# A mixture of experts that sums its output rows in DRAM by an adding DMA per block

## Chip, cores and metric

The kernel runs on one core of one Trainium2 chip. The metric is device time in microseconds; the profile is of one execution, and its times count from the start of its span.

## What is computed

1,024 tokens of 512 features pass four residual parts: a recurrent attention over a context (64 steps), a first mixture of experts, a plain attention, and a second mixture. The change touches the two mixtures alone:

```python
# first: 16 experts of inner size 256, four per token
scores = jax.nn.sigmoid(x @ gate_w.T) + bias
topk_w, topk_idx = jax.lax.top_k(scores, TOPK)
topk_w = topk_w / (jnp.sum(topk_w, axis=-1, keepdims=True) + 1e-20)
cw = jnp.sum(jax.nn.one_hot(topk_idx, E) * topk_w[..., None], axis=1)
z = jax.nn.silu(g) * u                       # g, u: x times each expert's weights
out = jnp.einsum('eti,ehi->th', z * cw.T[:, :, None], Wd)
out = out + jax.nn.silu(x @ Sg.T) * (x @ Su.T) @ Sd.T     # shared expert
# second: 16 experts of inner size 128, two per token by softmax, shared size 512
x = x + jnp.tanh(g_ffn[m]) * out
```

## The kernel before

Tokens lie in eight tiles of 128 (`NT`). The residual is `xres`, the normalized rows are `hid` and `hidT` (transposed), all in SBUF. Waits and semaphores are written by hand; each engine has one program in order. TensorE, VectorE (`v`), ScalarE (`c`), GpSimd (`g`) and SyncE (`sp`, with a DMA queue) run side by side. `m` is 0 for the first mixture (f0) and 1 for the second (f1).

A mixture goes like this. SyncE loads the shared expert's weights and stores the normalized rows to DRAM (`hd`, L360). VectorE's `route` takes the top 4 or 2 experts of every token and sorts all pairs of token and expert into blocks of 128 rows of one expert: 47 blocks in f0, 31 in f1 (`NB`, an upper bound; spare blocks work on row 0). Its result is `tli`, the token of every place of every block (L737, `list_rdy`), which TensorE makes by one-hot products, and tables of the expert (`eli`, `ebi`), the weight slot and the weights needed (`need`).

Then come the blocks. For each, GpSimd gathers 128 rows of `hd` into one of two buffers `xg` (L894), and a step behind lets TensorE through to the weights (`weights_there`, L889 to 890). TensorE transposes (`turn`, L1282), ScalarE copies (`turned`, L1014), TensorE multiplies by the expert's two weight matrices (`inner`, L1295, and `outer`, L1310) with a gate on ScalarE (L1018) and VectorE (L748, L751) and a turn of z (L1302, L755) between them. ScalarE takes the result to `ob` (L1023) and stores it to `y_d` in DRAM, block after block (L1025). SyncE loads the experts' weights into three (f0) or four (f1) slots as they come free; those after the first wait until the second gather has landed (L378).

`combine` follows: GpSimd gathers, for every tile, the four or two rows of `y_d` of every token (L904), and VectorE multiplies each by its weight `wk` and adds it to `xres` (L786). In f0 it then takes the statistics of the next layer norm (L416), in f1 the tiles are stored to the output (L391).

The shared expert is computed in steps, one for each tile and half: 8 in f0, 16 in f1. A step is `sh_in` (L1229), a gate (L1008, L601, L602), `sh_turn` (L1238), a copy (L598), `sh_out` (L1246) and the addition to `xres` (L608). TensorE and VectorE both run `sh_step`/`shared_step` at fixed places: the first `early` steps in `route`, the rest in the late stage with `combine`. `early` is 0 in f0 and 8 in f1.

Of the kernel before, what the change touches and what calls it, by code (L numbers as in the profile page):

```python
# [7 lines left out]
ALU = mybir.AluOpType  # L8
# [8 lines left out]
P = 128  # L17
# [14 lines left out]
E = 16  # L32
# [36 lines left out]
MOES = [Moe("f0", 256, 4, 1, 0, 3), Moe("f1", 128, 2, 2, 8, 4)]  # L69
# [3 lines left out]
def constants():  # L73

    p = np.arange(P)
    cols = {
        "ident": np.eye(P),
        "tcount": np.broadcast_to(np.arange(T)[None, :], (P, T)),
        "half": np.full((P, 2 * NT), -0.5),
        "spread": np.concatenate([np.eye(B), np.eye(B) * (np.arange(B) % 2 == 0), np.eye(B), np.eye(B) * (np.arange(B) % 2 == 1)], 1),  # L80
        "ones": np.ones((P, P)),
        "before": (p[:, None] < p[None, :]),
        "iota": np.broadcast_to(p[None, :], (P, P)),
        "tokid": p[:, None] + P * np.arange(NT)[None, :],
        "tri": np.broadcast_to((np.arange(E)[None, :] < np.arange(E)[:, None]).reshape(1, E * E), (P, E * E)),
        "gmask": 0.25 * (p[:, None] // HD == np.arange(G)[None, :]),
        "vmask": (p[:, None] // T == (np.arange(P)[None, :] // HD) % 2),
    }
    where, parts, at = {}, [], 0
    for name, c in cols.items():  # L90
        c = np.asarray(c, np.float32)
        if c.shape[0] < P:
            c = np.concatenate([c, np.zeros((P - c.shape[0], c.shape[1]), np.float32)], 0)
        where[name] = (at, c.shape[1])
        parts.append(c)
        at += c.shape[1]
    return np.ascontiguousarray(np.concatenate(parts, 1)), where


def build(nc, a, out):  # L100
    _, where = constants()
    with ExitStack() as ctx:
# [58 lines left out]
        work = sb("work", [P, 6, H])  # L161
        ctxw = work[:, :, :].rearrange("p c n -> p (c n)")[:, 0:8 * NG].rearrange("p (j n) -> p j n", j=8)
# [47 lines left out]
        xg = [work[:, i, :] for i in range(2)]  # L210
        xgT = [work[:, 2 + i, :].rearrange("p (c t) -> p c t", c=HC) for i in range(2)]
# [4 lines left out]
        ob = [work[:, 4 + i, :] for i in range(2)]  # L216
        lgT = ob
        NYG = 6
        yrow = [hid[:, i, :] for i in range(NYG)]
# [28 lines left out]
        wk = sb("wk", [P, NT, KM])  # L248
        NBH = NS * NBM
# [20 lines left out]
        tli = sb("tli", [P, NBM], I32)  # L270
        halfg = sb("halfg", [P, 4])
        hd = [nc.dram_tensor(f"hid_d{m}", [NTOK, H], F32).ap() for m in range(2)]
        yd = [nc.dram_tensor(f"y_d{m}", [mo.NB * P, H], F32).ap() for m, mo in enumerate(MOES)]

# [27 lines left out]
        qk_rdy v_rdy as_mm  smx_rdy am_rdy aexp_rdy at_mm aT_rdy ao_mm ao_used attb_mm att_x exp_in""".split()  # L302
        for mo in MOES:
            names += [f"{mo.tag}_{n}" for n in """hid_st logit_mm  act_done route_oh pos_mm  place_rdy low_rdy hot_mm w_ok w_use
            list_rdy eb_rdy w_in0 w_in1 w_in2 w_in3 xg_in0 xg_in1 xt_mm xt_rdy h_mm th_rdy  z_rdy zt_mm zt_rdy o_mm ob_rdy ob_st0 ob_st1
            sw_in sh_mm sh_th sh_z sh_zt sh_ztr sh_o sh_x yg_in0 yg_in1 yg_in2 yg_in3 yg_in4 yg_in5 yg_used""".split() if n != f"w_in{mo.R}"]
# [16 lines left out]
        def _(sp):  # L323
# [20 lines left out]

            def mixture(m):
# [49 lines left out]
        def _(v):  # L395
# [29 lines left out]
            def layernorm_apply(n):  # L425

                v.wait_ge(s["rstd_rdy"], n)
                if n >= 3:
                    v.wait_ge(s["f0_hid_st"], 16 * NT)
# [182 lines left out]
            def route(m):  # L612
# [38 lines left out]
                link(v.tensor_scalar(winv[:, :], winv[:, :], g_ffn, None, ALU.mult))  # L651
                link(v.tensor_tensor(wk[:, :, 0:K], top8[:, :, 0:K], winv[:, :].unsqueeze(2).broadcast_to([P, NT, K]), ALU.mult))
                shared_step(m, 1)
# [83 lines left out]
                v.tensor_copy(tli[:, 0:NB], bank[6][:, 0:NB]).then_inc(q("list_rdy"), 1)  # L737
                shared_step(m, 8)
# [32 lines left out]
            def combine(m):  # L771
                mo = MOES[m]
                q = lambda n: s[f"{mo.tag}_{n}"]
                late = mo.early < NT * mo.shared
                if late:
                    shared_step(m, mo.early, True)
                for n in range(NT * mo.K):
                    i, k = n // mo.K, n % mo.K
                    if k == 0:
                        if late:  # L780
                            shared_step(m, mo.early + i + 1, True)
                        v.wait_ge(q("sh_x"), NT * mo.shared - NT + i + 1)
                    v.wait_ge(q(f"yg_in{n % NYG}"), 16 * (n // NYG + 1))
                    if k > 0:
                        v.wait_ge(q("yg_used"), n)
                    ins = v.scalar_tensor_tensor(xres[:, i, :], yrow[n % NYG][:, :], wk[:, i, k:k + 1], xres[:, i, :],  # L786
                                                 ALU.mult, ALU.add)
                    ins.then_inc(q("yg_used"), 1)
                    if m == 0 and k == mo.K - 1:
                        v.wait_ge(q("yg_used"), n + 1)  # L790
                        tile_stats(i)
# [63 lines left out]
        def _(g):  # L855
# [17 lines left out]

            with g.Fori(0, L - 1) as l:
                g.wait_ge(s["pb_free"], l + 1)
                g.tensor_copy(prebuf[:, :, :], pre[:, l + 1, :, :]).then_inc(s["prebuf_rdy"], 1)
                keep(l)
            keep(L - 1)

            def gathers(m):  # L880
# [4 lines left out]
                g.wait_ge(q("hid_st"), 16 * NT)  # L885
# [13 lines left out]
                for par in range(2):  # L899
                    g.wait_ge(q(f"ob_st{par}"), 16 * ((mo.NB + 1 - par) // 2 + 1))  # L900
                for n in range(NT * mo.K):
                    if n >= NYG:
                        g.wait_ge(q("yg_used"), n - NYG + 1)
                    g.indirect_dma_start(out=yrow[n % NYG][:, :], out_offset=None, in_=yd[m],  # L904
                                         in_offset=bass.IndirectOffsetOnAxis(ap=sloti[:, n:n + 1], axis=0)).then_inc(q(f"yg_in{n % NYG}"), 16)
# [39 lines left out]
        def _(c):  # L945
# [43 lines left out]
            def mixture(m):  # L989
# [30 lines left out]
                def out_(b):  # L1020
                    c.wait_ge(q("o_mm"), b.n + 5)
                    c.wait_ge(q(f"ob_st{b.par}"), 16 * (b.h + 1))
# [11 lines left out]
                for par in range(2):  # L1034
                    c.sem_inc(q(f"ob_st{par}"), 16)
                c.sem_inc(q("ob_rdy"), 1)
                turned(Turn(0, 0))
                step(Turn(0, 0), first=True)
                with c.Fori(0, mo.loops) as j:
                    for c_ in range(1, 5):  # L1040
                        step(Turn(j, c_))
                for n in mo.tail:
# [39 lines left out]
        def _(t):  # L1082
# [121 lines left out]
            def mixture(m):  # L1204
# [72 lines left out]
                sh_step(8)  # L1277
# [178 lines left out]
```

## Time and profile before

| | us |
|---|---|
| median of 3 runs (lowest to highest) | 1392.74 (1392.61 to 1394.38) |
| the profiled execution | 1393.71 |
| its span | 1391.9 |

| engine | busy us | share of the span |
|---|---|---|
| TensorE, matmul | 1106.2 | 79% |
| VectorE | 642.6 | 46% |
| ScalarE | 374.3 | 27% |
| GpSimd | 203.9 | 15% |

About 1.8 us of the profiled execution's time lie outside its span. The shares are means over stages with different limits; the recurrence alone is the first 607 us. DMA moved 110 MB. In the profile PE is TensorE's matmuls, PEld its weight loads, DVE VectorE, ACT ScalarE, POOL GpSimd, and a name with q (SPq) an engine's DMA or sequencer queue.

### The profile page before, as it was taken

What the parts mean: (1) busy time and instruction counts of PE and PEld (TensorE: products, weight loads), DVE (VectorE), ACT (ScalarE), POOL (GpSimd) and SP (SyncE); (2) the same over time, 40 slices, a digit from 0 to 9 for tenths busy, and PEclk for the clock granted to TensorE, in tenths of its full rate; (3) what the DMA queues carried; (4) which work ended last, traced back from release to release, by engine and by line L of the source; (5) the groups of instructions that cost most, each with busy time, mean ns of one, the idle gap of its engine ahead of it and who ended that gap; (6) DMA issues with size and microseconds to landing.
All of it is one profiled execution on the core that took longest, in us unless ns stands there. A gap on an engine that the chain in (4) does not pass through costs nothing.

```text
span 1391.9 us, 37814 instructions
## 1 busy us (share of the span) xinstructions
PE 1106.2 (79%) x14151; PEld 730.6 (52%) x14152; DVE 642.6 (46%) x2224; ACT 374.3 (27%) x1198; POOL 203.9 (15%) x375
## 2 busy tenths in 40 slices
PE   3877777777777777871999999998577767888897
PEld 2576777767776767631444444443133333455653
DVE  5655555555455455347222212226668865412235
ACT  2322222222222222210222222220067730033320
POOL 0000000000000000000111111106422200022222
PEclk7755555555555555565999999999879989999999
DMA  7000000000000000112544553635300031187643
GB/s 201 17 0 0 0 0 0 0 0 0 0 0 0 0 0 0 41 65 64 216 136 136 167 195 131 235 147 143 106 1 0 0 136 39 37 265 238 201 136 113
DMA packets 38708, 110.13 MB, mean 79 GB/s; under 512 B 6485, under 2 KB 6869, under 8 KB 35990
## 3 DMA queue, kind: packets, MB, share of 16 engines
q1 hardware_dynamic: 17366, 56.29, 12.2%
q0 software_dynamic: 10080, 33.04, 8.4%
q10 hardware_dynamic: 11232, 20.45, 4.0%
q8 instruction: 13, 0.21, 0.1%
q14 instruction: 17, 0.14, 0.0%
HBM read 82.99 MB, written 26.77 MB: 79 GB/s over the span
## 4 chain that ended last, share of the span: by engine, by line
PE 51%; DVE 20%; issue 13%; ACT 8%; DMA 5%; SPq 1%; POOL 1%; DVEq 1%; POOLq 0%; ACTq 0%
PE bank L1295 14%; PE bank L1158 9%; PE bank L1310 7%; PE bank L1179 4%; DMA work<-hid_d,tli 3%; PE bank L1229 2%; PE bank L1246 2%; PE bank L1282 2%; PE bank L1169 2%; DVE xres L786 2%; ACT pact L1051 2%; PE bank L1135 2%; ACT prob L977 2%; ACT tg L980 2%; DVE gsum L557 1%
## 5 line engine op out<-in xcount | busy, mean ns | idle before, releaser
L1295 PE MATMUL bank<-region,work 128*128 x624 | 232.0, 515 | 4.3 <-POOLq L890 4.2
L1295 PEld LDWEIGHTS bank<-region,work 128*128 128x128 f32 x624 | 113.8, 192 | 80.7 <-issue 73.9
L1158 PE MATMUL bank<-va,th 128*16 128x2 f32 x4096 | 126.3, 167 | 28.8 <-ACT th L975 28.8
L1158 PEld LDWEIGHTS bank<-va,th 128*16 128x16 f32 x4096 | 119.3, 103 | 47.3 <-ACT th L975 45.8
L748 DVE SCALAR_TENSOR_TENSOR ga<-gth,bank 128x256 f32<-128x256 f32 (+1 forms) x78 | 28.7, 368 | 235.3 <-ACT gth L1018 235.3
L894 POOL DMA_INDIRECT work<-hid_d,tli x78 | 74.0, 949 | 417.7 <-PE bank L1282 227.9
L1135 PE MATMUL bank<-al,region 128*128 128x16 f16 x2080 | 115.9, 175 | 19.8 <-DVE al L553 18.9
L1310 PE MATMUL bank<-region,zT 128*128 x250 | 120.2, 593 | 1.2 <-DVE zT L755 1.2
L1135 PEld LDWEIGHTS bank<-al,region 128*128 128x128 f16 x2080 | 105.5, 104 | 29.1 <-DVE al L553 27.3
L1137 PE MATMUL bank<-al,region 128*128 128x16 f16 x2080 | 106.7, 174 | 0.0
L975 ACT ACTIVATE th<-pact 128x112 f32<-128x112 f32 (+1 forms) x320 | 73.3, 282 | 108.2 <-DVE pact L527 108.2
L1137 PEld LDWEIGHTS bank<-al,region 128*128 128x128 f16 x2080 | 102.2, 104 | 0.0
L1229 PE MATMUL bank<-region,hidT 128*128 128x512 f32 x192 | 86.9, 596 | 0.0
L506 DVE SCALAR_TENSOR_TENSOR encloc<-bank,wback,enc 128x128 f32<-128x128 f32 (+2 forms) x193 | 75.7, 392 | 9.2 <-issue 7.2
L1282 PEld LDWEIGHTS bank<-const,work 128*128 128x128 f32 x312 | 38.1, 143 | 70.1 <-DMA work<-hid_d,tli 37.5
L1014 ACT COPY work<-bank 128x512 f32<-128x512 f32 x78 | 45.6, 585 | 104.3 <-PE bank L1282 64.2
L1310 PEld LDWEIGHTS bank<-region,zT 128*128 128x128 f32 x250 | 47.4, 190 | 47.6 <-issue 46.1
L1023 ACT ACTIVATE work<-bank 128x512 f32<-128x512 f32 x78 | 46.6, 597 | 85.9 <-PE bank L1310 85.2
L1246 PE MATMUL bank<-region,zT 128*128 128x512 f32 x96 | 50.3, 649 | 24.3 <-DVE zT L598 24.3
L1282 PE MATMUL bank<-const,work 128*128 128x128 f32 x312 | 49.4, 282 | 24.7 <-DMA work<-hid_d,tli 24.2
L980 ACT ACTIVATE tg<-gsum,tscale 128x32 f32<-128x32 f32 x64 | 20.6, 321 | 179.8 <-DVE gsum L557 179.8
L755 DVE COPY zT<-bank 128x256 f32<-128x256 f32 (+1 forms) x78 | 29.0, 371 | 84.8 <-PE bank L1302 84.8
(244 smaller groups left out, 1618.0 us busy)
## 6 DMA issues: line engine op xcount, KB each, us to landing
y_d<-work ACTq DMA_DIRECT2D x78, 256.0 KB, 2.6
region<-in_w SPq DMA_DIRECT2D x16, 1024.0 KB, 5.4
region<-in_w SPq DMA_DIRECT2D x32, 512.0 KB, 5.7
hid_d<-hid SPq DMA_DIRECT2D x16, 256.0 KB, 4.0
region<-in_w SPq DMA_DIRECT2D x16, 256.0 KB, 4.8
region<-in_s SPq DMA_DIRECT2D x3, 1024.0 KB, 4.9
xres<-in_x SPq DMA_DIRECT2D x8, 256.0 KB, 4.3
region<-comb_d SPq DMA_DIRECT2D x2, 1024.0 KB, 10.4
```

What stands on the lines that cost most here:

```text
L506: return v.scalar_tensor_tensor(encloc[:, u0 * B:u1 * B], loc(u0, u1), wback[:, 0:1], enc[:, u0 * B:u1 * B], ALU.mult, ALU.add)
L894: g.indirect_dma_start(out=xg[b % 2][:, :], out_offset=None, in_=hd[m], in_offset=bass.IndirectOffsetOnAxis(ap=tli[:, b:b + 1], axis=0)).t ...
L975: c.activation(th[:, u0 * B:u1 * B], pact[:, u0 * B:u1 * B], ACT.Tanh).then_inc(s["th_rdy"], 1)
L1135: ins = t.matmul(dst, toep[:, w], al2[:, 0, 0:B], start=(u in FIRST), stop=False)
L1137: ins = t.matmul(dst, toep[:, w], al2[:, 1, 0:B], start=False, stop=(u + 1 in FIRST or u == NU - 1))
L1158: ins = t.matmul(EB[0:B, 2 * u:2 * u + 2], th[:, u * B:(u + 1) * B], va2[:, :], start=False, stop=(u == NU - 1))
L1179: ins = t.matmul(GT[:, q, 0:2, 2 * j:2 * j + 2], cwh[:, k, j, q * P:(q + 1) * P], al2[:, :, B + 2 * j:B + 2 * j + 2], start=(k == 0), stop ...
L1229: ins = t.matmul(bank[p_][:, :], hidT[:, c, i * P:(i + 1) * P], wshr[m][0][:, h, c, :], start=(c == 0), stop=(c == HC - 1))
L1246: ins = t.matmul(bank[3 + n % 2][:, :], zT[n % 2][:, c, :], wshr[m][1][:, n // NT, c, :], start=(c == 0), stop=(c == 1))
L1282: ins = t.transpose(bank[b.par][:, c * P:(c + 1) * P], xg[b.par][:, c * P:(c + 1) * P], ident)
L1295: ins = t.matmul(bank[2 + b.par][x * TG:(x + 1) * TG, 0:2 * I], xgT[b.par][:, c, x * TG:(x + 1) * TG], up[:, bass.ds(at[x], 1), c, :].rear ...
L1310: ins = t.matmul(bank[5][x * TG:(x + 1) * TG, :], zT[b.par][:, c, x * TG:(x + 1) * TG], down[:, bass.ds(at[x], 1), c, :].rearrange("p x n ...
```

## The change

Each block's output rows are multiplied by the token's weight for the expert, and added by an indirect DMA with an addition into `acc`, an array in DRAM with one row per token and 128 rows for unused places. `acc` is set to zero during the recurrence by 18 stores of a zero tile. Gathers of `y_d`, `y_d` itself and its stores go. A table `cwt` of each token's weights for all 16 experts (times half the gate) is made in `route` and stored behind each row of `hd`, whose rows grow from 512 to 528 numbers; ScalarE picks a block's column of it with two register loads. The list holds the token plus one, so that zero marks an unused place: `tli` for gathers, `tls` for the additions. GpSimd issues the addition of block b-5 behind the gather of block b; each addition waits for the landing of the one before (`acc_st`), since two may meet in one row. A gather now waits for ScalarE's copy of the buffer (`xt_rdy`), no longer for TensorE's transposes. At the end SyncE loads `acc` as eight tiles into `hid`, and VectorE adds them to `xres`. `early` becomes 5 in f0 and 13 in f1; in f1 the steps 8 to 12 follow the list. ScalarE's loop over blocks is written out.

```diff
-MOES = [Moe("f0", 256, 4, 1, 0, 3), Moe("f1", 128, 2, 2, 8, 4)]
+MOES = [Moe("f0", 256, 4, 1, 5, 3), Moe("f1", 128, 2, 2, 13, 4)]
...
+            sp.wait_ge(s["zero_rdy"], 1)
+            for m in range(2):
+                for i in range(NT + 1):
+                    sp.dma_start(acc[m][i * P:(i + 1) * P, :], hid[:, 0, :]).then_inc(s["zero_st"], 16)
...
-                    sp.dma_start(hd[m][i * P:(i + 1) * P, :], hid[:, i, :]).then_inc(q("hid_st"), 16)
+                    sp.dma_start(hd[m][i * P:(i + 1) * P, 0:H], hid[:, i, :]).then_inc(q("hid_st"), 16)
+                sp.wait_ge(q("cwt_rdy"), 1)
+                sp.dma_start(hd[m].rearrange("(i p) n -> p i n", p=P)[:, :, H:HX], cwt[:, :, :]).then_inc(q("hid_st"), 16)
...
+                sp.wait_ge(q("acc_st"), 16 * mo.NB)
+                for i in range(NT):
+                    sp.dma_start(hid[:, i, :], acc[m][i * P:(i + 1) * P, :]).then_inc(s[f"acc_in{i}"], 16)
...
+                link(v.tensor_tensor(ohs[:, 0:NK, :].rearrange("p (i k) e -> p i k e", k=K), oh.rearrange("p (i k) e -> p i k e", k=K),
+                                     wk[:, :, 0:K].unsqueeze(3).broadcast_to([P, NT, K, E]), ALU.mult))
+                link(v.tensor_reduce(cwt[:, :, :], ohs[:, 0:NK, :].rearrange("p (i k) e -> p i e k", k=K), AX.X, ALU.add))
+                v.sem_inc(q("cwt_rdy"), 1)
...
-                v.tensor_copy(tli[:, 0:NB], bank[6][:, 0:NB]).then_inc(q("list_rdy"), 1)
-                shared_step(m, 8)
+                v.tensor_scalar(padf[:, 0:NB], bank[6][:, 0:NB], 0.0, cn("pad"), ALU.is_equal, ALU.mult)
+                link(v.tensor_scalar(tli[:, 0:NB], bank[6][:, 0:NB], -1.0, 0.0, ALU.add, ALU.max))
+                v.scalar_tensor_tensor(tls[:, 0:NB], bank[6][:, 0:NB], -1.0, padf[:, 0:NB], ALU.add, ALU.add).then_inc(q("list_rdy"), 1)
+                for n in range(8, mo.early + 1):
+                    shared_step(m, n)
...
+                def gathered(i):
+                    v.wait_ge(q("sh_x"), mo.total - NT + i + 1)
+                    v.wait_ge(s[f"acc_in{i}"], 16 * (m + 1))
+                    v.tensor_tensor(xres[:, i, :], xres[:, i, :], hid[:, i, :], ALU.add).then_inc(q("acc_used"), 1)
+                    if m == 0 and i > 0:
+                        v.wait_ge(q("acc_used"), i)
+                        tile_stats(i - 1)
+
+                given = 0
+                for n in range(mo.early, mo.total + 1):
+                    shared_step(m, n, True)
+                    ready = NT if n == mo.total else (0, 0, 3, 5, 5)[n - mo.early]
+                    for i in range(given, ready):
+                        gathered(i)
+                    given = ready
...
+                def add_rows(b):
+                    g.wait_ge(q("ob_rdy"), b + 2)
+                    if b > 0:
+                        g.wait_ge(q("acc_st"), 16 * b)
+                    g.indirect_dma_start(out=acc[m], out_offset=bass.IndirectOffsetOnAxis(ap=tls[:, b:b + 1], axis=0),
+                                         in_=ob[b % 2][:, :], in_offset=None, compute_op=ALU.add).then_inc(q("acc_st"), 16)
+
                 for b in range(mo.NB):
-                    g.wait_ge(q("xt_mm"), b + 1)
+                    if b >= 2:
+                        g.wait_ge(q("xt_rdy"), b - 1)
                     g.indirect_dma_start(out=xg[b % 2][:, :], out_offset=None, in_=hd[m],
                                          in_offset=bass.IndirectOffsetOnAxis(ap=tli[:, b:b + 1], axis=0)).then_inc(q(f"xg_in{b % 2}"), 16)
+                    if b >= 5:
+                        add_rows(b - 5)
                     if b > 0:
                         weights_there(b - 1)
                 weights_there(mo.NB - 1)
...
+                for b in range(mo.NB - 5, mo.NB):
+                    add_rows(b)
...
                 def turned(b):
+                    r = c.value_load(ebi[0:1, b.n:b.n + 1], min_val=0, max_val=E - 1)
+                    e = c.value_load(eli[0:1, bass.ds(r, 1)], min_val=0, max_val=E - 1)
                     c.wait_ge(q("xt_mm"), b.n + 3)
+                    c.copy(wv[:, b.slot:b.slot + 1], xg[b.par][:, bass.ds(e + H, 1)])
...
-                    c.mul(ob[b.par][:, :], bank[5][:, :], 0.5).then_inc(q("ob_rdy"), 1)
-                    c.wait_ge(q("ob_rdy"), b.n + 2)
-                    c.dma_start(yd[m][bass.ds(b.n * P, P), :], ob[b.par][:, :]).then_inc(q(f"ob_st{b.par}"), 16)
+                    if b.n >= 2:
+                        c.wait_ge(q("acc_st"), 16 * (b.n - 1))
+                    c.mul(ob[b.par][:, :], bank[5][:, :], wv[:, b.slot:b.slot + 1]).then_inc(q("ob_rdy"), 1)
```

## Rows read from the trace of the kernel before

**Rows 1.** By stage: stretch, us, busy PE, PEld, DVE, ACT, POOL; clock, DMA, GB/s.
```profile
0.00:607.00 607.00, 464.08 (x11568) 396.64 (x11569) 314.27 (x1453) 147.12 (x598) 41.24 (x198) 0.53 0.06 15
...
654.00:938.00 284.00, 276.27 (x845) 136.59 (x846) 59.46 (x141) 72.97 (x140) 44.43 (x47) 0.99 0.50 169
...
1212.00:1340.00 128.00, 107.00 (x468) 75.48 (x469) 26.82 (x93) 45.24 (x93) 27.39 (x29) 0.99 0.69 216
```

**Rows 2.** Timeline, f0's late stage: start, us, instruction, idle before and its releaser.
```profile
938.70 3.60 PE L1229 MATMUL bank<-region,hidT 128*128 128x512 f32 x8
...
1005.87 0.69 DVE L416 BATCH_NORM_STATS2 stats<-xres 128x6 f32<-128x512 f32 x1
```

**Rows 3.** Timeline, f1's late stage.
```profile
1338.89 3.60 PE L1229 MATMUL bank<-region,hidT 128*128 128x512 f32 x8
...
1344.14 3.60 PE L1229 MATMUL bank<-region,hidT 128*128 128x512 f32 x8
...
1349.51 3.60 PE L1229 MATMUL bank<-region,hidT 128*128 128x512 f32 x8
...
1387.84 1.61 DVE L786 SCALAR_TENSOR_TENSOR xres<-hid,wk,xres 128x512 f32<-128x512 f32 x2
```

**Rows 4.** Timeline, VectorE in f0's routing stage.
```profile
625.45 0.71 DVE L634 MAX8 top<-sc 128x8 f32<-128x16 f32 x8
...
628.43 1.01 DVE L644 TENSOR_REDUCE msum<-onehot 128x128 f32<-128x512 f32 x1
...
653.31 0.21 DVE L737 CAST tli<-bank 128x47 int32<-128x47 f32 x1 [0.60 <-PE bank L1275]
```

**Rows 5.** Timeline, VectorE in f1's routing stage, at the second and third shared step.
```profile
1163.20 0.42 DVE L598 COPY zT<-bank 128x256 f32<-128x256 f32 x1
...
1165.77 0.75 DVE L608 SCALAR_TENSOR_TENSOR xres<-bank,halfg,xres 128x512 f32<-128x512 f32 x1 [0.43 <-PE bank L1246]
...
1175.57 0.42 DVE L598 COPY zT<-bank 128x256 f32<-128x256 f32 x1
...
1179.86 0.75 DVE L608 SCALAR_TENSOR_TENSOR xres<-bank,halfg,xres 128x512 f32<-128x512 f32 x1 [3.09 <-PE bank L1246]
```

**Rows 6.** Timeline, f1's gathers and first transposes.
```profile
1210.29 0.95 POOL L894 DMA_INDIRECT work<-hid_d,tli  x1 [0.30 <-issue]
...
1212.42 0.66 PE L1282 MATMUL bank<-const,work 128*128 128x128 f32 x4 [1.42 <-DMA work<-hid_d,tli]
...
1213.78 0.66 PE L1282 MATMUL bank<-const,work 128*128 128x128 f32 x4 [0.71 <-DMA work<-hid_d,tli]
...
1227.04 0.94 POOL L894 DMA_INDIRECT work<-hid_d,tli  x1 [4.45 <-PE bank L1282]
...
1321.32 0.95 POOL L894 DMA_INDIRECT work<-hid_d,tli  x1 [2.19 <-PE bank L1282]
1324.61 0.94 POOL L894 DMA_INDIRECT work<-hid_d,tli  x1 [2.35 <-PE bank L1282]
```

**Rows 7.** Timeline, GpSimd in f0's blocks.
```profile
678.90 0.94 POOL L894 DMA_INDIRECT work<-hid_d,tli  x1 [4.86 <-PE bank L1282]
684.71 0.94 POOL L894 DMA_INDIRECT work<-hid_d,tli  x1 [4.86 <-PE bank L1282]
```

**Rows 8.** DMA queues in f1's block stage (1212 to 1340), and its stores' landing.
```profile
q0 software_dynamic: 2398, 7.85, 22.2%
q10 hardware_dynamic: 4320, 7.87, 16.4%
...
y_d<-work ACTq DMA_DIRECT2D x31, 256.0 KB, 2.6
```

**Rows 9.** Timeline, SyncE's DMA issues as f0's blocks begin.
```profile
660.14 0.33 SPq L370 DMA_DIRECT2D region<-in_w  x1
661.24 0.34 SPq L369 DMA_DIRECT2D region<-in_w  x1
```

**Rows 10.** ScalarE in f1's blocks by line: busy us, mean ns, idle before, releasers.
```profile
L1014 ACT COPY work<-bank 128x512 f32<-128x512 f32 x31 | 18.1, 585 | 38.0 <-PE bank L1282 26.2 <-ACT work L1023 9.4 <-issue 2.3
```

More of the change, by code:

```diff
@@ L66, in next @@
         return Turn(self.j, self.c + d)
-MOES = [Moe("f0", 256, 4, 1, 0, 3), Moe("f1", 128, 2, 2, 8, 4)]
+MOES = [Moe("f0", 256, 4, 1, 5, 3), Moe("f1", 128, 2, 2, 13, 4)]
+HX = H + E
+OBN = 2
 NEG = -1e30
@@ L83, in constants @@
         "iota": np.broadcast_to(p[None, :], (P, P)),
-        "tokid": p[:, None] + P * np.arange(NT)[None, :],
+        "tokid": 1 + p[:, None] + P * np.arange(NT)[None, :],
+        "pad": NTOK + 1 + p[:, None],
         "tri": np.broadcast_to((np.arange(E)[None, :] < np.arange(E)[:, None]).reshape(1, E * E), (P, E * E)),
@@ L160, in build @@
         wback = sb("wback", [P, 1])
-        work = sb("work", [P, 6, H])
-        ctxw = work[:, :, :].rearrange("p c n -> p (c n)")[:, 0:8 * NG].rearrange("p (j n) -> p j n", j=8)
+        work = sb("work", [P, 4 * H + 2 * HX])
+        ctxw = work[:, 0:8 * NG].rearrange("p (j n) -> p j n", j=8)
         cwh = sb("cwh", [P, 2, 8, NG], F16)
@@ L209, in build @@
         wshr = [weight_slots(9216, 1, 256), weight_slots(6144, 2, 256)]
-        xg = [work[:, i, :] for i in range(2)]
-        xgT = [work[:, 2 + i, :].rearrange("p (c t) -> p c t", c=HC) for i in range(2)]
+        xg = [work[:, 4 * H + i * HX:4 * H + (i + 1) * HX] for i in range(2)]
+        xgT = [work[:, i * H:(i + 1) * H].rearrange("p (c t) -> p c t", c=HC) for i in range(2)]
         gth = [sb(f"gth{i}", [P, 256]) for i in range(2)]
@@ L215, in build @@
         zT = [sb(f"zT{i}", [P, 2, P]) for i in range(2)]
-        ob = [work[:, 4 + i, :] for i in range(2)]
+        ob = [work[:, (2 + i) * H:(3 + i) * H] for i in range(2)]
         lgT = ob
-        NYG = 6
-        yrow = [hid[:, i, :] for i in range(NYG)]
         NBM = MOES[0].NB
@@ L248, in build @@
         wk = sb("wk", [P, NT, KM])
+        cwt = sb("cwt", [P, NT, E])
+        wv = sb("wv", [P, 4])
+        padf = sb("padf", [P, NBM])
         NBH = NS * NBM
@@ L270, in build @@
         tli = sb("tli", [P, NBM], I32)
+        tls = sb("tls", [P, NBM], I32)
         halfg = sb("halfg", [P, 4])
-        hd = [nc.dram_tensor(f"hid_d{m}", [NTOK, H], F32).ap() for m in range(2)]
-        yd = [nc.dram_tensor(f"y_d{m}", [mo.NB * P, H], F32).ap() for m, mo in enumerate(MOES)]
+        hd = [nc.dram_tensor(f"hid_d{m}", [NTOK, HX], F32).ap() for m in range(2)]
+        acc = [nc.dram_tensor(f"acc_d{m}", [NTOK + P, H], F32).ap() for m in range(2)]
         amask = sb("amask", [P, T])
@@ L427, in layernorm_apply @@
                 v.wait_ge(s["rstd_rdy"], n)
-                if n >= 3:
-                    v.wait_ge(s["f0_hid_st"], 16 * NT)
+                if n == 2:
+                    v.wait_ge(s["zero_st"], 16 * 2 * (NT + 1))
                 for i in range(NT):
@@ L773, in combine @@
                 q = lambda n: s[f"{mo.tag}_{n}"]
[L774 to L791, printed above, removed]
+                def gathered(i):
[12 more added lines that the diff above has]
+                    given = ready
+                if m == 0:
+                    v.wait_ge(q("acc_used"), NT)
+                    tile_stats(NT - 1)
             def attention():
@@ L872, in keep @@
                 g.tensor_copy(shist[:, l + 1, :], s2[:, :]).then_inc(s["shist_rdy"], 1)
+            g.memset(hid[:, 0, :], 0.0).then_inc(s["zero_rdy"], 1)
             with g.Fori(0, L - 1) as l:
@@ L884, in gathers @@
                 g.wait_ge(q("list_rdy"), 1)
-                g.wait_ge(q("hid_st"), 16 * NT)
+                g.wait_ge(q("hid_st"), 16 * (NT + 1))
                 def weights_there(b):
@@ L898, in gathers @@
                 weights_there(mo.NB - 1)
[L899 to L905, printed above, removed]
+                for b in range(mo.NB - 5, mo.NB):
+                    add_rows(b)
             def attention_operands():
@@ L1032, in step @@
                         out_(b.next(-1))
-                for par in range(2):
-                    c.sem_inc(q(f"ob_st{par}"), 16)
                 c.sem_inc(q("ob_rdy"), 1)
+                c.wait_ge(q("eb_rdy"), 1)
                 turned(Turn(0, 0))
                 step(Turn(0, 0), first=True)
[L1039 to L1042, printed above, removed]
+                for n in range(1, mo.NB):
                     step(Turn(0, n), last=n == mo.NB - 1)
@@ L1276, in mixture @@
                              stop=(n == NK - 1)).then_inc(q("hot_mm"), 1)
-                sh_step(8)
+                for n in range(8, mo.early + 1):
+                    sh_step(n)
                 def turn(b):
```

12 lines of the change are left out of this document (6 added, 6 removed).

## Prediction

> **What bounds the kernel now.** I read the busy time by stage first [rows 1]. The recurrence fills the first 607 us and the change leaves its instructions alone; DMA is busy 6% of it. Behind it come two mixtures, f0 (47 blocks of 128 rows) and f1 (31 blocks). Each has a routing stage, a block stage and a late stage, in which rows are gathered back and shared steps run. In the block stages TensorE is busy 97% (f0) and 84% (f1) at a clock of 0.99, the 2.4 GHz level, and in f1 the DMA engines are busy 69%. The reader should see that f0's blocks belong to TensorE, while f1's are shared between TensorE and DMA.
>
> Next the timelines of the late stages. In f0 the first late shared matmul starts at 938.70 and the last statistics end at 1006.56 [rows 2]: 67.9 us. In f1 the same stretch runs from 1338.89 to 1389.45 [rows 3], and there a shared step costs TensorE 5.37 us (1344.14 to 1349.51).
>
> Then the routing stages, which hang on VectorE: f0's own chain from the top-8 to the row list takes 28 us with no shared step in it [rows 4]; f1's carries eight [rows 5].
>
> Last, GpSimd's queue. It issues one gather per block, 5.81 us apart in f0, TensorE's own period [rows 7], and 3.29 us apart in f1 where nothing stalls [rows 6]. From the sixth gather of f1 (1227.04) to the last (1324.61) 25 intervals take 97.6 us, 3.90 each: stalls for weights are in that [rows 6].
>
> **Late stages (removed and added).** 48 gathers and 48 scaled adds go, and five of eight shared steps leave each late stage. f1's eight steps take 1338.89 to 1387.84, 48.95 us [rows 3]; minus 5 x 5.37 this is 22.1 for three. New there: a plain add per 128x512 tile, about 0.72 us by the scaled add (1.61 for two [rows 3]) and the statistics (0.69 [rows 2]). In f0 three adds and two statistics stand before the last step (3.6, less the 1.6 that stood there in f1: 2.0), and five adds and six statistics behind it (7.9). So 22.1 + 2.0 + 7.9 = 32.0 against 67.9: **-35.9**. In f1 three adds stand before the last step (+0.5) and five behind it (3.6): 26.2 against 50.6: **-24.4**. The eight loads of the summed array (256 KB each) are costed at nothing: behind the last block come one add (about 4.2 us, below), issues 0.5 us apart, a landing of some 3 us, so the first tile is there about 9 us into the late stage; three steps and their ends cover about 16.
>
> **Routing of f0.** Five steps now stand among VectorE's routing operations, in six places (an end of the fifth follows it). Prices come from f1, which does this already. Its second step takes 1163.20 to 1166.52, 3.3 us; its third 1175.57 to 1180.61, 5.0, since TensorE has to wait for a copy that VectorE makes only then [rows 5]. The other four places wait for one matmul group or less, like the second step: 3.4 each. 3.3 + 5.0 + 4 x 3.4 = 21.9. The table of weights per expert adds a product over 512 elements and a reduction (0.7 and 1.01, the latter as the one at 628.43 [rows 4]) with links, 1.8; the changed list 0.5. Sum **+24.2**, so the list is ready near 677.7 rather than 653.5. Bounds: VectorE's own five steps at 2.0 each and the 2.3 extra, 12.3, if TensorE never makes it wait; 5 x 5.37 + 2.3, 29, if it always does.
>
> **Before f1's blocks.** Five more steps follow the list: 5 x 5.37 = 26.9, plus 1.2 for the two extras, minus the 2.1 us in which TensorE waited for the first two gathers. The first transposes, at 1212.42 [rows 6], move by **+26.0**. What lies under these steps is won: weights 1 to 3, which wait for the second gather, now land before the blocks begin. From the first transposes to the sixth gather took 14.6 us; now the third gather leaves about 1.7 us behind them (transposes, ScalarE's copy), lands in 3.5, and three more follow about 1.5 apart: 9.7 as an estimate, so **-4.9**.
>
> **The adds in the block stage.** This is the term that decides. GpSimd now has per block, in order: gather b, add of block b-5, wait for weights b-1. Every add waits for the landing of the one before, and gather b+1 stands behind it. So the stage can go no faster than one add from issue to landing. No row shows an adding DMA. Below: a gather from issue to use, 1210.29 to 1213.78, 3.49 us [rows 6], for it makes the same descriptors and reads as much DRAM. Above: a gather and then a store end to end, 3.49 + 2.6 [rows 8] = 6.1. The nearest is the gather plus the engine time of a second stream: stores keep each DMA engine 16.4% of 128 us for 31 blocks, 0.68 us [rows 8]. I take 3.49 + 0.68, about 4.2. In f0 that lies under the 5.81 period and costs nothing; it would from 5.8 up. In f1 it takes 25 x 4.2 = 105.0 in place of 97.6: **+7.4**. Behind the last gather six adds are left, 25 us, where TensorE needs about 14 to its late stage [rows 3, 6]; the remaining 11 and the load end about when the three late steps do, so nothing more is due.
>
> The Trainium skill (Collectives: The Full Stack, The bandwidth ceiling: the fold count and why AG ≠ RS ≠ AR) says that a sum made in the DMA engines is slower than a copy because it has two sources to read, and measures about half the rate. No row of this trace shows that; by it the second stream would cost as much as the gather's own, which is the third rival below.
>
> **Costed at nothing, with their cover.** ScalarE drops the store's issue and gains two register loads and a one-column copy per block. SP's queue shows 0.77 us from the end of one issue to the next with one register load between them [rows 9], so at most 0.77 each. ScalarE's block in f1 becomes some 0.6 + 0.3 + 0.6 + 1.5 + 0.2 = 3.2 us (an eviction [rows 10], a gate, an eviction, two register loads, the copy), under 4.2; at 3.3 it would be nearly the bound. A gather now waits for ScalarE's copy rather than for the transposes, some 2 us later in f1; two blocks at 4.2 leave 8.4 us for it. Without the add chain's slack that would cost up to 0.6 per block. Behind a late gather TensorE's transposes wait, and behind these all else. The 18 zero stores (4.7 MB) and the memset fall into the first 607 us, where DMA is idle [rows 1]; SP has nothing due then. The weight table's store, 1,024 pieces of 64 bytes, joins SP's queue behind the eight stores of hidden rows; GpSimd waits for it only with the list, some 20 us on. SP's wait for all adds stands behind the last weights, so nothing queues behind it but the loads.
>
> **Sum.** f0: -35.9 + 24.2 = -11.7. f1: 26.0 - 4.9 + 7.4 - 24.4 = +4.1. Together -7.6. The profiled execution took 1393.71, so 1386.1; it stood 0.97 above the median of the runs, so the median should be about 1385.
>
> **Rivals.**
> *The add is the bound and it is long (slower).* For it: every adding DMA is alone in flight, and DMA is already busy 69% in f1, so weights stretch it. Against: f1 then slows and the load on DMA falls. At 5.0 us per add f1's blocks cost 20.0 more and the six left over another 4.8, so -7.6 becomes +17: 1410. It decides against the change from about 4.45 up. At the upper bound of 6.1, f0 pays 0.3 per block too and the time is near 1455.
> *The add hides (faster).* At 3.9 or less the 7.4 goes, and the weights that landed early may take another 5 from f1's stalls: -15 to -20, 1373 to 1378. For it: gather and add overlap in flight; against: the 3.49 was seen with the weight queue idle.
> *The gains are eaten exactly (no change).* If the second stream costs as much as the gather's own, 22.2% of 128 us over 30 gathers, 0.95 [rows 8], an add takes 4.4: f1 pays 5.0 more and about 1 at the end. That leaves -1.6: 1391.
> *The shared steps only move.* If routing hides none of f0's five steps (29 instead of 24.2) the sum is -3, still near no change; it shares the third rival's chance.
>
> **How the numbers follow.** A measurement of this kernel tells 0.2%, 2.8 us, from no change. The forecast, adds of 4.0 to 4.35, has 0.35; the hidden add 0.18; no change 0.14; the long add 0.33. Faster 0.53, same 0.14, slower 0.33. The likeliest case alone spans 1380 to 1390. The range runs from the hidden add with weights won (1373, with 2 for the lower bound of routing) to an add of 5.0 (1410): 1371 to 1411, which leaves the longest adds out.
>
> **What would show it.** The list of f0 ready near 678; its late stage 32 us long, f1's 26; f1's first transposes near 26 us after the place where they stood, with weights 1 to 3 already landed; gathers of f0 still 5.81 apart; gathers of f1 about 4.2 apart, each ended by the landing of an add. Wrong would be: gathers in f0 apart by more than 5.81 (the add is over 5.8), GpSimd in f1 waiting for ScalarE or for weights rather than adds, or late steps that wait for the summed tiles.

## Result: slower by 3.7%, and the profile after

The changed kernel took 1445.58 us (median of 4; 1442.81 to 1447.12) against 1392.67 for the kernel before: a ratio of 1.0372 [1.0355, 1.0389]. I had forecast 1385 and a range of 1371 to 1411, so both the direction and the range were wrong. The profiled execution took 1447.12, its span 1445.3, 53.4 more than before.

Three views give the account. First the windows, at the places of [rows 1] (columns as there):

```profile
679.32:978.12 298.80, 280.11 (x846) 137.16 (x847) 59.53 (x141) 80.80 (x187) 117.81 (x92) 0.98 0.63 160
1242.60:1414.12 171.52, 120.68 (x467) 76.60 (x466) 27.61 (x94) 47.54 (x123) 74.40 (x58) 0.95 0.62 144
```

f0's blocks went from 284 to 299 us, f1's from 128 to 172. In f1 the DMA engines are less busy than before (0.62 against 0.69) and so is TensorE: 121 us of 172, 70% against 84%. Whatever sets the pace is a wait, not a full engine. The chain of work that ended last names it, and so do the groups (busy us, mean ns of one, idle before and its releaser):

```profile
PE 28%; DMA 27%; DVE 17%; issue 16%; ACT 8%; POOLq 1%; POOL 1%; DVEq 1%; SPq 0%; ACTq 0%
DMA acc_d<-work,tls 25%; PE bank L1186 9%; PE bank L1207 4%; PE bank L1197 2%; PE bank L1163 2%; ACT prob L1007 2%; PE bank L1324 2%; ACT pact L1079 2%; ACT tg L1010 1%; PE bank L1257 1%; PE bank L1117 1%; DVE gsum L573 1%; ACT th L1005 1%; DVE encloc L522 1%; DVE dn L565 1%
...
L921 POOL DMA_INDIRECT acc_d<-work,tls x78 | 123.6, 1584 | 217.5 <-ACT work L1057 162.6
L927 POOL DMA_INDIRECT work<-hid_d,tli x78 | 76.9, 986 | 241.7 <-DVE tls L759 140.7
```

DMA holds 27% of that chain, 25 of them in one item, `acc_d<-work,tls`: the landings of the adds. And GpSimd needs 1584 ns to make an add's descriptors (its list, below) where a gather's take 986. The timeline of GpSimd, at the last adds of f0, where no gather and no weight load is in flight, shows whole cycles (start, us, instruction, idle before and its releaser):

```profile
970.84 1.55 POOL L921 DMA_INDIRECT acc_d<-work,tls  x1 [3.79 <-DMA acc_d<-work,tls]
976.01 1.55 POOL L921 DMA_INDIRECT acc_d<-work,tls  x1 [3.62 <-DMA acc_d<-work,tls]
981.14 1.55 POOL L921 DMA_INDIRECT acc_d<-work,tls  x1 [3.58 <-DMA acc_d<-work,tls]
```

Here an add starts every 5.13 to 5.17 us, and each idle time ends with the landing of the add before. All eight intervals with nothing beside them, the last four of each mixture, lie between 5.1 and 5.6 and average 5.3. In f1, with gathers between the adds, ScalarE and GpSimd look like this:

```profile
1299.97 0.69 ACT L1057 ACTIVATE work<-bank,wv 128x512 f32<-128x512 f32 x1 [3.43 <-DMA acc_d<-work,tls]
1300.66 1.59 POOL L921 DMA_INDIRECT acc_d<-work,tls  x1 [2.67 <-ACT work L1057]
...
1303.92 0.99 POOL L927 DMA_INDIRECT work<-hid_d,tli  x1 [1.68 <-SPq L387]
1305.59 0.69 ACT L1057 ACTIVATE work<-bank,wv 128x512 f32<-128x512 f32 x1 [3.50 <-DMA acc_d<-work,tls]
1306.28 1.59 POOL L921 DMA_INDIRECT acc_d<-work,tls  x1 [1.37 <-ACT work L1057]
```

Each landing (at 1299.97 and 1305.59, 5.6 apart) releases ScalarE's output copy L1057, which had waited for a buffer, and 0.69 later, as that copy ends, the next add starts (1300.66, 1306.28). The trace names the copy as the releaser. But at the end of f0 the next add also starts 0.73 behind a landing (the add of 976.01 lands 4.40 after its start, the next starts 5.13 after it), with no copy named; in f1 it is 0.77. And by the program an add needs its own block's copy, which an earlier landing had already released. So the copy may be a coincidence or a part of a second loop; an experiment has to say.

Part by part, from GpSimd's statistics step of one stage to that of the next, in us:

| stretch | before | after | difference | forecast |
|---|---|---|---|---|
| f0: statistics to first gather | 46.7 | 71.3 | +24.7 | +24.2 |
| f0: first gather to late stage | 284.9 | 298.8 | +13.9 | 0 |
| f0: late stage to statistics | 68.9 | 32.2 | -36.7 | -35.9 |
| f1: statistics to first transposes | 74.2 | 101.1 | +26.9 | +26.0 |
| f1: to the sixth gather | 14.6 | 10.9 | -3.8 | -4.9 |
| f1: 25 intervals of gathers | 97.6 | 138.8 | +41.2 | +7.4 |
| f1: last gather to late stage | 14.3 | 21.9 | +7.6 | 0 |
| f1: late stage to the end | 53.0 | 31.2 | -21.8 | -24.4 |

The rest, 1.4, lies ahead of f0 and in the attention. The rows at these places (f0's late stage as in [rows 2], the list as in [rows 4], f1's as in [rows 6] and [rows 3]):

```profile
678.81 0.21 DVE L759 SCALAR_TENSOR_TENSOR tls<-bank,padf 128x47 int32<-128x47 f32 x1
...
978.12 3.60 PE L1257 MATMUL bank<-region,hidT 128*128 128x512 f32 x8
...
1010.31 1.67 POOL L882 TENSOR_TENSOR rstd<-vareps,const 128x8 f32<-128x8 f32 x1 [22.29 <-DVE vareps L439]
...
1242.60 1.04 PE L1311 MATMUL bank<-const,work 128*128 128x128 f32 x8
...
1253.45 0.94 POOL L927 DMA_INDIRECT work<-hid_d,tli  x1 [2.92 <-ACT work L1047]
...
1392.24 0.98 POOL L927 DMA_INDIRECT work<-hid_d,tli  x1 [0.30 <-issue]
...
1414.12 5.58 PE L1257 MATMUL bank<-region,hidT 128*128 128x512 f32 x8
```

In the last row eight matmuls take 5.58 us where the same eight took 3.60 in [rows 3]: TensorE had idled 4.29 us for a buffer that an add held, and the granted clock of that stretch is 0.64: part of it ran at the lower of the two levels, 1.2 and 2.4 GHz.

### The profile page after: what moved, and what is told of

It is laid out like the page before. It is cut to its first block, busy times and chain, and to the rows that moved or that the text cites. A ratio compares the mean times of both kernels' runs of the same rounds, so it can differ in the third digit from the quotient of the medians.

```text
span 1445.3 us, 38207 instructions
## 1 busy us (share of the span) xinstructions
PE 1131.9 (78%) x14151; PEld 737.5 (51%) x14152; DVE 619.2 (43%) x2200; ACT 385.6 (27%) x1277; POOL 276.2 (19%) x406
## 4 chain that ended last, share of the span: by engine, by line
PE 28%; DMA 27%; DVE 17%; issue 16%; ACT 8%; POOLq 1%; POOL 1%; DVEq 1%; SPq 0%; ACTq 0%
DMA acc_d<-work,tls 25%; PE bank L1186 9%; PE bank L1207 4%; PE bank L1197 2%; PE bank L1163 2%; ACT prob L1007 2%; PE bank L1324 2%; ACT pact L1079 2%; ACT tg L1010 1%; PE bank L1257 1%; PE bank L1117 1%; DVE gsum L573 1%; ACT th L1005 1%; DVE encloc L522 1%; DVE dn L565 1%
## 5 line engine op out<-in xcount | busy, mean ns | idle before, releaser
L1324 PE MATMUL bank<-region,work 128*128 x624 | 236.8, 524 | 2.7 <-POOLq L915 2.1
L921 POOL DMA_INDIRECT acc_d<-work,tls x78 | 123.6, 1584 | 217.5 <-ACT work L1057 162.6
L1324 PEld LDWEIGHTS bank<-region,work 128*128 128x128 f32 x624 | 117.3, 198 | 80.5 <-issue 73.6
L1339 PE MATMUL bank<-region,zT 128*128 x250 | 124.8, 612 | 39.7 <-ACT work L1057 39.7
L927 POOL DMA_INDIRECT work<-hid_d,tli x78 | 76.9, 986 | 241.7 <-DVE tls L759 140.7
L1057 ACT ACTIVATE work<-bank,wv 128x512 f32<-128x512 f32 x78 | 53.6, 687 | 229.2 <-DMA acc_d<-work,tls 208.0
L1257 PE MATMUL bank<-region,hidT 128*128 128x512 f32 x192 | 90.2, 614 | 0.0
L1274 PE MATMUL bank<-region,zT 128*128 128x512 f32 x96 | 54.0, 691 | 27.5 <-DVE zT L614 27.5
L543 DVE TENSOR_TENSOR pact<-encloc,bank 128x112 f32<-128x112 f32 (+1 forms) x320 | 65.3, 254 | 0.2 <-PE bank L1180 0.2
```

Of the source, the lines that this page charges most:

```text
L543: v.tensor_tensor(pact[:, sl].rearrange("p (u b) -> p u b", b=B), encloc[:, sl].rearrange("p (u b) -> p u b", b=B), SW.unsqueeze(1).broadc ...
L921: g.indirect_dma_start(out=acc[m], out_offset=bass.IndirectOffsetOnAxis(ap=tls[:, b:b + 1], axis=0), in_=ob[b % 2][:, :], in_offset=None, ...
L1257: ins = t.matmul(bank[p_][:, :], hidT[:, c, i * P:(i + 1) * P], wshr[m][0][:, h, c, :], start=(c == 0), stop=(c == HC - 1))
L1324: ins = t.matmul(bank[2 + b.par][x * TG:(x + 1) * TG, 0:2 * I], xgT[b.par][:, c, x * TG:(x + 1) * TG], up[:, bass.ds(at[x], 1), c, :].rear ...
L1339: ins = t.matmul(bank[5][x * TG:(x + 1) * TG, :], zT[b.par][:, c, x * TG:(x + 1) * TG], down[:, bass.ds(at[x], 1), c, :].rearrange("p x n ...
```

## Experiments

**Theory 1:** the adds, each waiting for the landing of the one before, set the pace. Rivals: GpSimd's time for two descriptor lists per block (2); the two output buffers (3); weights and adds competing for the DMA engines (4). Ratios are to the kernel before, on the same chip.

**Two arrays in turn.** Even and odd blocks add into arrays of their own.

```
-                    if b > 0:
-                        g.wait_ge(q("acc_st"), 16 * b)
-                    g.indirect_dma_start(out=acc[m], ...
+                    if b > 1:
+                        g.wait_ge(q(f"acc_st{b % 2}"), 16 * (b // 2))
+                    g.indirect_dma_start(out=acc[m][b % 2], ...
```

> Blocks add into two arrays in turn, even and odd, so an add waits for the one two before it and two are in flight; 16 loads and 16 tile adds at the end instead of 8 and 8. Theory 1 (the chain of adds, each waiting for the landing of the one before, sets the pace): f0's gathers go back to 5.8 apart (13.9 us of the block stage come back), f1's 25 intervals fall from 138.8 us to 98 to 105, some 5 to 7 come back behind the last gather, and the extra loads and tile adds cost about 5 in each late stage: 1392 to 1405. Theory 2 (GpSimd's own time for the two descriptor lists, 1.59 and 0.99, and what lies around them): f1 stays near 5.5 per block, 1445 to 1457. Theory 3 (only two output buffers): as theory 2, since there are still two. Theory 4 (the DMA engines are full): f1 stays above 5, since the bytes are the same.

Measured: 1423.08, 1.022 [1.0198, 1.0243]. f0's blocks are back (46 gather intervals of 5.77 against 6.02 in the changed kernel and 5.65 before), but f1's adds are 4.68 apart (140.5 us over 30) and its 25 gather intervals take 126.1, not 98 to 105. The time is above theory 1's range, and 5.04 per gather is what I had given to theory 4. Theory 1 explains 22 us; something stays.

**Four output buffers**, the chain kept.

```
+        ob = ob + [hid[:, i, :] for i in range(2)]
...
-                    if b.n >= 2:
-                        c.wait_ge(q("acc_st"), 16 * (b.n - 1))
+                    if b.n >= 4:
+                        c.wait_ge(q("acc_st"), 16 * (b.n - 3))
```

> The changed kernel with four output buffers instead of two, so ScalarE's output copy waits for the add four before; each add still waits for the one before. Theory 1: no change, f1's gathers 5.5 apart, 1442 to 1449. Theory 3 (TensorE and ScalarE wait for the two buffers): f1's gathers under 4.5 apart and the time under 1425.

Measured: 1450.75, 1.0405 [1.0374, 1.0435]; f1's adds 5.77 apart. That is 2 above the expected range and no gain. With the chain there, the buffers cost nothing: in its profile TensorE reaches f1's late stage 8.8 us sooner behind the last gather, and the late stage, waiting for the same adds, is 7.6 longer. In f1's blocks the landing is now named as the add's releaser, as here:

```profile
1299.29 1.59 POOL L922 DMA_INDIRECT acc_d<-hid,tls  x1 [2.39 <-DMA acc_d<-hid,tls]
1301.18 0.99 POOL L928 DMA_INDIRECT work<-hid_d,tli  x1 [0.30 <-issue]
1305.01 1.59 POOL L922 DMA_INDIRECT acc_d<-work,tls  x1 [2.84 <-DMA acc_d<-hid,tls]
```

The next add still starts 0.77 behind a landing. The releaser that the trace of the changed kernel named for the add, ScalarE's copy, was a coincidence.

**Both: two arrays and four buffers.**

```
+        ob = ob + [hid[:, i, :] for i in (6, 7)]
...
+                    if b.n >= 4:
+                        c.wait_ge(q(f"acc_st{b.par}"), 16 * (b.n // 2 - 1))
```

> Two arrays in turn and four output buffers. With two arrays f1's adds go out in pairs 3.2 apart and then pause (1273.29, 1276.48, then 1283.04), 4.6 to 5.0 per block. If the pause is a loop through the buffers (ScalarE's output copy waits for the add two before, its copy of the next block's rows stands behind that, and the gather and the next add behind those on GpSimd), two more buffers break it: f1's adds 4.0 to 4.3 apart, 1403 to 1415. If the DMA engines are the limit (busy 77% there, an add alone keeps them 2.3 us), nothing changes: 1420 to 1426. Two loads start later than with two arrays alone, which costs up to 2.

Measured: 1407.21, 1.0103 [1.0083, 1.0123]; f1's adds 4.17 apart. So there were two loops in parallel, and each alone is enough to hold f1 down: behind the chain (5.6) stood the buffers (4.7). GpSimd's two lists per block are all still there at 4.17, so theory 2 does not make the 5.6. How the second works shows in the two-array kernel, on ScalarE and GpSimd:

```profile
1269.80 0.69 ACT L1070 ACTIVATE work<-bank,wv 128x512 f32<-128x512 f32 x1 [4.57 <-DMA acc_d<-work,tls]
1271.06 0.19 ACT L1059 COPY wv<-work 128x1 f32 x1 [0.57 <-issue]
...
1272.00 0.99 POOL L940 DMA_INDIRECT work<-hid_d,tli  x1 [3.92 <-ACT work L1060]
1273.29 1.59 POOL L934 DMA_INDIRECT acc_d<-work,tls  x1 [0.30 <-SPq L390]
```

The output copy waits 4.57 us for an add to free its buffer. The copies of the next rows (L1059, L1060) stand behind it on ScalarE, the gather waits for those, and the next add stands behind the gather on GpSimd. Between 1255 and 1370 such waits of ScalarE add up to 53.9 us there. With four buffers one is left between 1255 and 1360 (engine, line, releaser: us in total, times, longest):

```profile
ACT hid L1072 <- DMA acc_d<-work,tls: 0.6, 1, 0.6
```

**Fewer weight bytes**, in the changed kernel and with two arrays.

```
-  sp.dma_start(up[:, r % mo.R, :, :], ...
-  sp.dma_start(down[:, r % mo.R, :, :], ...
+  hc = HC if r < mo.R else 1
+  sp.dma_start(up[:, r % mo.R, 0:hc, :], ...
+  ic = mo.IC if r < mo.R else 1
+  sp.dma_start(down[:, r % mo.R, 0:ic, :], ...
```

> The changed kernel that loads, from the fourth (f0) and fifth (f1) expert on, only a quarter of the first and a half (f0) or all (f1) of the second weight matrix, so the products of most blocks use stale weights. Theory 4 (weights in flight stretch the adds): f0's block stage gets back most of its 13.9 us, f1's gathers go to the undisturbed cycle of an add, 5.1 to 5.3 apart, and the time falls by 18 to 26, to 1420 to 1428. If weights have no part in it, 1440 or more. If GpSimd's waits for weights set f1's pace, f1's gathers fall under 4.5.

> Two arrays in turn, and from the fourth (f0) and fifth (f1) expert on only a quarter of the first and a half (f0) or all (f1) of the second weight matrix, so most blocks use stale weights. If the DMA engines' time limits the two-array kernel in f1, taking away weight bytes brings f1's adds to 4.0 to 4.2 apart and the time to 1400 to 1410. If it is the loop through the buffers or GpSimd's queue, f1 stays at 4.4 or more, over 1414.

Measured: 1432.55, 1.0281 [1.0251, 1.0311], and 1418.02, 1.0175 [1.0151, 1.0199]. The first is 5 above the expected range. In it f0's block stage gets its loss back (284.7 us; 284.9 before, 298.8 changed; 46 intervals of 5.72 on average, 5.65 before the change). Beside a weight load an add of the changed kernel takes longer than a block lasts, as here in f0, where the load is issued at 797.43, and the landing of the add of 797.35 releases ScalarE 9.1 us later:

```profile
797.35 1.59 POOL L921 DMA_INDIRECT acc_d<-work,tls  x1 [2.60 <-DMA acc_d<-work,tls]
797.43 0.33 SPq L383 DMA_DIRECT2D region<-in_w  x1
...
806.45 0.69 ACT L1057 ACTIVATE work<-bank,wv 128x512 f32<-128x512 f32 x1 [5.21 <-DMA acc_d<-work,tls]
```

f1's adds stay 5.65 apart, though the weights' queue keeps the engines 9.5% instead of 17.1% of that stretch. I had expected 5.1 to 5.3 there. Its gathers are not under 4.5 either, so GpSimd's waits for weights do not set f1's pace. The queues and landings of that run's f1 show the rest; an add lands 4.9 us after its issue as in the changed kernel (4.9), against 4.6 at its last adds, where no gather is in flight:

```profile
q0 software_dynamic: 5038, 12.03, 52.2%
q1 hardware_dynamic: 3168, 4.33, 9.5%
...
acc_d<-work,tls POOLq DMA_INDIRECT x23, 4.9
```

4.9 and the 0.77 from landing to the next start make the 5.65. With two arrays fewer weight bytes bring little too (adds 4.49 apart, from 4.68), so theory 4 holds for f0 and hardly for f1.

**Rows written, not added**, with one array and with two.

```
-  in_=ob[b % 2][:, :], in_offset=None, compute_op=ALU.add)
+  in_=ob[b % 2][:, :], in_offset=None)
```

> The changed kernel with every wait kept, but the rows of a block are written over the old ones by the indirect DMA and not added (the sum over a token's experts is left out). Theory 1a (the chain is slow because a transfer that adds is slow: in the changed kernel its descriptor list takes 1.59 against 0.99 us for a gather, and it keeps the DMA engines some 1.8 to 2.3 us against 0.9): the list falls to about 1.0, the engine time to under 1, the cycle of the last adds of f0 from 5.13 to 3.6 to 4.0, f1's gathers from 5.55 to 4.0 to 4.3 apart, and the time to 1395 to 1412. Theory 1b (any indirect DMA that waits for the landing of the one before is as slow): cycle over 4.8, time over 1435.

> Two arrays in turn, and rows written over the old ones, not added (the sum left out): neither the chain nor the cost of adding in the DMA engines is there, the bytes and the number of descriptor lists are. If what two arrays leave over in f1 (4.6 to 5.0 per block against 3.9 before) is the DMA engines' time for adding, f1's gathers go to 3.8 to 4.1 apart and the time to 1393 to 1405. If it is GpSimd's second list per block or the wait for ScalarE's copy, they stay at 4.5 or more and the time over 1415.

Measured: 1391.82, 0.9991 [0.9974, 1.0007], and 1401.33, 1.0065 [1.004, 1.0089]. With the same waits and plain transfers the time is that of the kernel before, 3 below the range I expected: 53.8 us (1445.6 less 1391.8) are the price of adding. The equal time is a balance, though: in the profiles f0 is 13.7 us shorter than before the change and f1 12.5 longer. The groups, and the landing in f1's blocks:

```profile
L921 POOL DMA_INDIRECT acc_d<-work,tls x78 | 77.0, 987 | 104.4 <-ACT work L1057 67.9
...
acc_d<-work,tls POOLq DMA_INDIRECT x24, 2.9
```

A list takes 0.99 us instead of 1.58, and a transfer lands after 2.9 instead of 4.9. Theory 1a is right, 1b is out: plain transfers, each waiting for the one before, are 4.3 apart in f1 on average, beside weight loads, and 3.4 where nothing is beside them, as at the end of f1:

```profile
1360.72 0.97 POOL L921 DMA_INDIRECT acc_d<-work,tls  x1 [2.45 <-DMA acc_d<-work,tls]
1364.15 0.97 POOL L921 DMA_INDIRECT acc_d<-work,tls  x1 [2.46 <-DMA acc_d<-work,tls]
```

With nothing added, the second array only costs (9.5 us: 16 loads and tile adds instead of 8). As an estimate, if it costs the same with adds, the 53.8 us of adding divide into 32 for the chain (22.5 that two arrays return and the 9.5 that they cost) and 22 (1423.1 less 1401.3) for what a dearer add still does with two in flight. Four buffers return 16, and f1's 25 gather intervals are then 4.43 each, as with plain writes into two arrays (4.42).

**Half the columns added.**

```
-  acc = [nc.dram_tensor(f"acc_d{m}", [NTOK + P, H], F32) ...
-  in_=ob[b % 2][:, :], in_offset=None, compute_op=ALU.add)
+  acc = [nc.dram_tensor(f"acc_d{m}", [NTOK + P, H // 2], F32) ...
+  in_=ob[b % 2][:, 0:H // 2], in_offset=None, compute_op=ALU.add)
```

> The changed kernel adding only the first 256 of 512 columns (1 KB pieces, the other half of the sum left out). If an add's time goes by its bytes, the DMA engines' part of it halves (2.26 to 1.1 us) and the cycle of the last adds falls from 5.13 to about 4.0, f1's gathers to about 4.3 apart: 1400 to 1415. If it goes by its 128 descriptors or is a fixed latency, the cycle stays over 4.8 and the time over 1430. The list's 1.59 us should not change in either case.

Measured: 1413.05, 1.0141 [1.0076, 1.0206]. The last cycles of f0 take 4.3 to 4.6, the list still 1.58, and an add lands 3.9 after its issue in f1: between 2.9 (plain, 256 KB) and 4.9 (added, 256 KB). So an add's cost goes partly by its bytes (1.0 us per 128 KB) and partly by its list. f1's adds were 4.9 apart, more than the 4.3 I expected.

**The two halves of the change alone.** The kernel before with the shared steps moved, and the changed kernel with them moved back:

```
-MOES = [Moe("f0", 256, 4, 1, 0, 3), Moe("f1", 128, 2, 2, 8, 4)]
+MOES = [Moe("f0", 256, 4, 1, 5, 3), Moe("f1", 128, 2, 2, 13, 4)]
```

> The kernel before (rows stored by block and gathered back) with 5 of 8 and 13 of 16 shared steps ahead of the blocks; nothing else changed. By the working of the prediction: f0's list later by 22 us, f1's blocks later by 26 to 30 and shorter by 5; f0's late stage is then set by its 32 gathers (four per tile, 5.7 to 7.2 us) and falls only by 8 to 15, f1's by its 16 and falls by about 18. Together slower by 10 to 25: 1403 to 1418. If the shared steps hid under the routing, the time would be at or under 1385. If moving the steps is where the 53 us went, it would be near 1440.

```
-MOES = [Moe("f0", 256, 4, 1, 5, 3), Moe("f1", 128, 2, 2, 13, 4)]
+MOES = [Moe("f0", 256, 4, 1, 0, 3), Moe("f1", 128, 2, 2, 8, 4)]
```

> The changed kernel with the shared steps back where they were, none of 8 and 8 of 16 ahead of the blocks. Theory 1: the adds cost what they cost, f1's gathers stay 5.4 to 5.6 apart; the routing stages get back 22 and 27 us and the late stages lose about the same (31 to 53, 28 to 50): 1440 to 1452. If the shared steps were the loss, the time would be near 1395 or less.

Measured: 1409.40, 1.0125 [1.0102, 1.0148], and 1448.69, 1.0408 [1.0383, 1.0432]. Moving the steps costs 16 while rows are gathered back (10 of it in f0, whose stretch grows from 400.4 to 410.6); with the adds it gains 3, little more than the spread of the runs. The adds are the loss.

**Adds only where they have room.** f0, whose blocks last 5.8 us, adds into two arrays, its tile adds placed under the last shared steps; f1 is as before. With three and with five steps ahead in f0:

```
+  shared_step(m, 7, True)
+  some((3, 4), (0, 1))
+  shared_step(m, 8, True, mid=lambda: some((5, 6), (2, 3, 4, 5)))
+  some((7,), (6, 7))
```

> f0 adds its rows into two arrays in turn, with 3 of 8 shared steps ahead of its blocks and the tile adds of its late stage ordered by hand (those of finished tiles under the last shared steps); f1 is as in the kernel before, with 8 of 16 steps ahead and rows gathered back. With two arrays f0 had given 6 us back (394.3 against 400.4 from its statistics to the next), its late stage waits 5.7 us on VectorE, and two steps fewer under the routing are worth 7 where the late stage has room for them: f0 some 10 to 20 shorter than before, f1 the same: 1373 to 1384, faster than both. If the sum of f0's tile adds, not their order, sets the late stage: 1386 to 1390.

> As the run with three steps ahead, with 5 of 8 shared steps ahead of f0's blocks as in the change. The order of the tile adds alone is worth 5 to 7 us of the two-array kernel's late stage: f0 10 to 13 shorter than before, 1379 to 1384. If it is worth nothing, 1386 to 1390.

Measured: 1390.51, 0.9981 [0.9971, 0.9991], and 1387.00, 0.9945 [0.9924, 0.9966]. The second is faster than both kernels, by 0.55% against the one before, and slower than the 1379 to 1384 I expected; in its profile f0 is 12.8 us shorter (387.6 against 400.4), and f1, which should be as before, 4.8 longer; why stays open. Three steps ahead miss my forecast: there f0 is only 4.4 shorter. From 988.92 to the end of the stage VectorE works there without a gap, so its tile adds and statistics set the end, and the steps taken out of the routing only joined the queue.

## Why the prediction was wrong

**What held.** Every term outside the adds is within 3 us (table): f0's routing, both late stages, f1's first transposes and the shorter start. The loads of the summed array hid as said: in f1 they are issued from 1427.46 on, and the last shared step ends on VectorE at about 1439.4. That was closer than I had said: the first tile landed 15.9 us into the late stage (1430.01), not 9, against a cover put at 16. The steps ran longer than that, and the first tile add came 18.6 in.

**What failed: the time of one add per block.** I took 4.2 us; the trace has 5.3 on average with nothing beside it and 5.6 in f1. The 4.2 was a gather from issue to use, 3.49, and 0.68 for a second stream. The second stream was about right: behind its list an add is some 3.0 in flight (4.6 from issue to landing, less 1.55 to 1.59), a gather some 2.54 (3.49 less 0.95 [rows 6]), so 0.5 more. Two parts were missing. I had taken it that an add makes the same descriptors as a gather, but its list is longer (1.55 to 1.59 against 0.95, +0.6). And I had set the pace by one add from issue to landing, but a chain also pays the time from a landing to the next list (0.73 to 0.77). 3.49 + 0.5 + 0.6 + 0.7 is 5.3. In f1 the flight grows by another 0.3. That plain writes in f1 are 4.3 apart, near my 4.2, is luck: undisturbed they are 3.4 apart (2.7 to the landing, 0.75 to the next start), and landings beside weight loads, of up to 7.4 us, stretch the mean.

The rule that I had weighed is the Trainium skill's (Collectives: The Full Stack, The bandwidth ceiling: the fold count and why AG ≠ RS ≠ AR): about half a copy's rate for a sum made in the DMA engines, measured there between cores. The trace agrees when a gather is taken for the copy: between 1401.20 and 1427.40 five adds alone keep the engines 36.7% of 26.2 us,

```profile
q0 software_dynamic: 720, 1.31, 36.7%
```

or 1.9 us each, where a gather takes 0.95 [rows 8]. A plain write of the same rows keeps them only 0.64 (the last writes of the run without adding), a third. By the rule alone the cycle came to 4.4 and the change to nothing won.

**How it became 53 us.** f1's 25 intervals cost 41.2 where 7.4 stood, and the adds left over behind the last gather 7.6 where I had them cost nothing. In f0 I had 1.6 us of slack per block (5.81 against 4.2) and called it free; the real slack is 0.2 to 0.7, and the weight loads use that up: 13.9, which vanish with fewer weight bytes. Against their forecasts these three make 55 of the 61 us between forecast and result.

**The rivals.** The long add is what happened, with a chance of 0.33; my point of decision, 4.45, and the price beyond it had the right order (5.0 was to give 1410, 6.1 about 1455; an add of 5.1 to 5.6 gave 1446). The range stopped at an add of 5.0 although the text's own upper bound was 6.1: the bounds held the truth and the range did not. Against the long add I had set that a slower f1 puts less load on the DMA engines. That is true (0.62 against 0.69) and did not help: in f1 the adds stay 5.65 apart even with half the weight bytes.

**What no run settles:** how much of the 0.3 by which f1's cycle exceeds the undisturbed one belongs to the gather in flight; landing at 4.9 against 4.6 speaks for it, but no run took the gathers away. Open too is why an add's list takes GpSimd longer than a write's.

## What to carry to other kernels

When a change makes transfers wait for one another, price the whole cycle (descriptor list, flight, and the time from landing to the next start), and where no row shows the operation, let the range reach the upper bound. Before calling a serial chain free, compare its cycle with the period of every stage it runs in, transfers that share the engines included. And a chain that is cut may uncover a second loop of nearly the same length: here the buffers behind it; more of them alone had gained nothing.

## What was not expected of the hardware

- An indirect DMA that adds takes GpSimd 1.58 us for its list of 128 rows, and one that writes or gathers 0.99; the 1.58 stays when the rows are halved.
- It lands 4.9 us after its issue in f1's blocks, against 2.9 for plain writing of the same rows.
- From a landing to the start of a list that waited for it alone pass 0.73 to 0.78 us, for adds and plain writes alike.
